# Fourteen chunks a batch turned in blocks, three block buffers, and rings of two

**Profile.** How to read it: one execution, slowest core, us unless ns; L and a number is a source line. 1 busy time by engine, 2 the same in 40 slices (tenths; PEclk the granted TensorE clock), 3 DMA queues, 4 the chain that set the end, 5 groups by cost and what they waited for, 6 DMA issues and landing times.

```text
span 2395.2 us, 71987 instructions
## 1 busy us (share of the span) xinstructions
PE 2310.2 (96%) x20691; PEld 2300.8 (96%) x20691; DVE 2145.0 (90%) x11285; ACT 2187.2 (91%) x6874; POOL 1227.4 (51%) x1241
## 2 busy tenths in 40 slices
PE   0699999999999999999999999999999999999998
PEld 0599999999999999999999999999999999999998
DVE  6899998999989998999989999899998999988887
ACT  0499999999999999999999999999999999999998
POOL 0155555555555555555555555555555555555555
PEclk9999999999999999999999999999999999999999
DMA  9799999999989999899998999989999899798996
GB/s 386 308 308 326 325 348 286 285 330 334 324 278 294 336 331 333 245 325 331 335 322 248 321 340 311 332 253 341 323 346 283 277 330 332 231 243 223 275 278 206
DMA packets 671632, 729.78 MB, mean 305 GB/s; under 512 B 527504, under 2 KB 527888, under 8 KB 671248
## 3 DMA queue, kind: packets, MB, share of 16 engines
q1 hardware_dynamic: 612928, 489.04, 69.3%
q10 hardware_dynamic: 58320, 236.15, 25.4%
HBM read 489.16 MB, written 235.93 MB: 303 GB/s over the span
## 4 chain that ended last, share of the span: by engine, by line
PE 95%; DVE 2%; DMA 2%; SPq 0%; issue 0%; POOL 0%; ACT 0%; POOLq 0%; DVEq 0%; ACTq 0%
PE mix_ps L662 34%; PE logit_ps L646 34%; PE turn_ps L655 16%; PE xT_ps L626 12%; DVE stats L446 2%; DMA slab<-in_x_dram 2%; SPq L248 0%; PE logit_ps L605 0%; PE logit_ps L612 0%; DVE shift_sb L497 0%; ACT y_sb L390 0%; PE logit_ps L599 0%; POOLq L80 0%; POOL x_sb L368 0%; POOL spread L344 0%
## 5 line engine op out<-in xcount | busy, mean ns | idle before, releaser
L368 POOL TENSOR_TENSOR x_sb<-x_sb,y_sb 128x384 f32<-128x384 f32 x960 | 962.7, 1003 | 842.7 <-ACT y_sb L390 842.7
L390 ACT ACTIVATE y_sb<-mix_ps,rsum 128x128 f32<-128x128 f32 x3600 | 1054.5, 369 | 62.0 <-DVE rsum L513 53.0
L497 DVE CUSTOM_DVE_ANT_0 shift_sb<-logit_ps,bias_sb 128x128 f32<-128x128 f32 x3600 | 895.3, 298 | 197.8 <-PE logit_ps L646 192.3
L662 PE MATMUL mix_ps<-pat_aug,prob_sb 128*128 128x129 f32 x7200 | 1003.3, 276 | 0.7 <-ACT prob_sb L403 0.7
L662 PEld LDWEIGHTS mix_ps<-pat_aug,prob_sb 128*128 128x128 f32 x7200 | 898.2, 192 | 2.2 <-ACT y_sb L390 0.6
L646 PE MATMUL logit_ps<-M_sb,xT_sb 128*128 128x128 f32 x5058 | 703.0, 275 | 0.0
L446 DVE BATCH_NORM_STATS2 stats<-slab 128x6 f32<-128x360 f32 x1280 | 651.3, 519 | 4.5 <-DMA slab<-in_x_dram 4.5
L646 PEld LDWEIGHTS logit_ps<-M_sb,xT_sb 128*128 128x128 f32 x5058 | 631.3, 192 | 0.0
L403 ACT ACTIVATE prob_sb<-turn_ps 128x384 f32<-128x384 f32 x1200 | 607.2, 506 | 1.4 <-PE turn_ps L655 1.4
L655 PE MATMUL turn_ps<-ident,shift_sb 128*128 128x128 f32 x3600 | 589.1, 273 | 0.0
L397 ACT ACTIVATE shift_sb<-shift_sb,low_sb 128x128 f32<-128x128 f32 x1200 | 484.1, 403 | 13.8 <-DVE low_sb L497 13.8
(11 more groups left out here) (55 smaller groups left out, 637.5 us busy)
## 6 DMA issues: line engine op xcount, KB each, us to landing
slab<-in_x_dram SPq DMA_DIRECT2D x400, 576.0 KB, 7.7
x_sb<-in_x_dram SPq DMA_DIRECT2D x320, 576.0 KB, 6.6
out_dram<-x_sb ACTq DMA_DIRECT2D x320, 576.0 KB, 5.7
out_dram<-slab ACTq DMA_DIRECT2D x80, 576.0 KB, 4.7
raw_sb<-in_x_dram SPq DMA_DIRECT2D x320, 144.0 KB, 6.4
slab<-in_x_dram SPq DMA_DIRECT2D x116, 144.0 KB, 5.6
Wk_sb<-in_L_conv_Wk_dram ACTq DMA_DIRECT2D x1, 64.0 KB, 4.3
pat_aug<-in_L_conv_pattern_dram ACTq DMA_DIRECT2D x1, 64.0 KB, 5.5
```

What stands on the lines that cost most here:

```text
L368: pool.tensor_tensor(group_columns(g), group_columns(g), y_sb[:, g % RING, :], ALU.add).then_inc(added, 1)
L390: last = act.activation(tile(y_sb, g % RING, t), tile(mix_ps, g % BANKS, t, C, W1), ACT.Copy, scale=rsum[:, g % RING, t:t + 1])
L497: last = dve.tensor_tensor_reduce(tile(shift_sb, g % RING, t), tile(logit_ps, g % BANKS, t), bias_sb[:, :], 1.0, HIGHEST, ALU.add, ALU.min ...
L662: last = pe.matmul(tile(mix_ps, g % BANKS, t, W1, W1), tile(prob_sb, g % RING, t), pat_aug[:, :], start=True, stop=True)
```

**Old kernel.**

| what | value |
|---|---|
| time, median of 3 | 2398.04 us (2397.41 to 2399.46) |
| profiled execution: its time, its span | 2397.09 us, 2395.2 us |
| TensorE busy | 2310.2 us, 96% |
| VectorE busy | 2145.0 us, 90% |
| ScalarE busy | 2187.2 us, 91% |
| GpSimd busy | 1227.4 us, 51% |
| chain that ended last | 95% TensorE, 2% VectorE, 2% DMA |
| DMA moved | 729.78 MB, mean 305 GB/s; 671,632 packets, 527,504 of them under 512 B |
| from issue to landing, median | x chunk 6.6 us, slab piece 7.7 us, a quarter of a block read 6.4 us, store from x_sb 5.7 us |
| granted TensorE clock, mean | 0.997 |

**Task.**

```python
# x: (8, 200, 288, 128) float32; pattern (128, 128), Wq, Wk (128, 128), bq, bk (128,)
xn = group_norm(x, 32 groups over rows, columns and 4 channels each)   # per batch
pat_k = pattern @ Wk.T + bk
qry = einsum('bnld,ed->bnle', xn, Wq) + bq
weight = softmax(einsum('kd,bnld->bnlk', pat_k, qry) / sqrt(128), axis=3)
out = x + einsum('bnlk,kd->bnld', weight, pattern)
```

**Patch.** In batches before the last, the chunks turned in blocks are listed in TURNED: 14 of a batch's 50, alternately three and four chunks apart, where before it was every fourth, 12. In the first batch, where only chunks from 16 on are turned so, it is 9 and not 8. The last batch keeps its own list. A third buffer takes block reads; they are issued nine chunks ahead, not ten, and a chunk's three transposes are two steps apart, not four. The rings of turned x, of probabilities and of results go from three buffers to two.

```diff
--- before.py
+++ after.py
@@ -25,14 +25,17 @@
 NG = 32
 EPS = 1e-5
 RING = 3
+DOUBLE = 2
 BANKS = 2
 
 
 
 BLOCK = 32
 BLOCKS = P // BLOCK
-RAWS, LAST_RAWS = 2, 6
-READ_LEAD = 10
+RAWS, LAST_RAWS = 3, 6
+READ_LEAD = 9
+
+TURNED = (1, 4, 8, 11, 15, 18, 22, 25, 29, 32, 36, 39, 43, 46)
 
 LAST_TURNED = (0, 2, 4)
 LAST_GROUPS = len(LAST_TURNED) * GROUP_CHUNK
@@ -64,7 +67,7 @@
     assert C == P and K == P
     tokens = H * W_
     assert tokens == P * CHUNKS * CHUNK_T
-    assert SLABS == 2 * SLAB_BUFS and XBUFS + RAWS == HELD
+    assert SLABS == 2 * SLAB_BUFS and XBUFS + RAWS >= HELD
     CW = C // NG
     W1 = C + 1
     inv_sqrt_d = float(C) ** -0.5
@@ -87,11 +90,11 @@
         slab = sb("slab", [P, SLAB_BUFS, SLAB_CHUNKS, CHUNK_T * C])
         x_sb = sb("x_sb", [P, XBUFS, CHUNK_T * C])
         raw_sb = sb("raw_sb", [P, RAWS, CHUNK_T * C])
-        xT_sb = sb("xT_sb", [P, RING, TILES * P])
+        xT_sb = sb("xT_sb", [P, DOUBLE, TILES * P])
         shift_sb = sb("shift_sb", [P, RING, TILES * K])
         low_sb = sb("low_sb", [P, RING])
-        prob_sb = sb("prob_sb", [P, RING, TILES * P])
-        y_sb = sb("y_sb", [P, RING, TILES * C])
+        prob_sb = sb("prob_sb", [P, DOUBLE, TILES * P])
+        y_sb = sb("y_sb", [P, DOUBLE, TILES * C])
         rsum = sb("rsum", [P, RING, TILES])
         ident = sb("ident", [P, P])
         mean_w = sb("mean_w", [P, P])
@@ -183,7 +186,7 @@
         def in_blocks(w):
 
             b, a = divmod(w, CHUNKS)
-            return w >= BLOCKS_FROM and (a % 5 in LAST_TURNED and a > 0 if b == B - 1 else a % 4 == 2)
+            return w >= BLOCKS_FROM and (a % 5 in LAST_TURNED and a > 0 if b == B - 1 else a in TURNED)
 
 
         by_blocks = [w for w in range(B * CHUNKS) if in_blocks(w)]
@@ -204,7 +207,7 @@
         def raw_reader(n):
 
             if n < RAWS:
-                return XBUFS + n
+                return XBUFS + n if XBUFS + n < HELD else -1
             if n < first_last:
                 return by_blocks[n - RAWS]
             return by_blocks[n - LAST_RAWS] if n >= first_last + LAST_RAWS else -1
@@ -212,7 +215,7 @@
         def turn_step(w, i):
 
             if w < (B - 1) * CHUNKS:
-                return w * GROUP_CHUNK + 4 * i - 10
+                return w * GROUP_CHUNK + 2 * i - 7
             e = (block_number[w] - first_last) * GROUP_CHUNK + i
             return (B - 1) * STEPS + 1 + e * 5 * GROUP_CHUNK // LAST_GROUPS
 
@@ -236,7 +239,7 @@
             if g in turned_at:
                 w, i = divmod(g, GROUP_CHUNK)
                 return raw_of(block_number[w])[:, i * TILES * P:(i + 1) * TILES * P]
-            return xT_sb[:, turn_number[g] % RING, :]
+            return xT_sb[:, turn_number[g] % DOUBLE, :]
 
         def tile(ap, buf, t, width=P, step=P):
             return ap[:, buf, t * step:t * step + width]
@@ -365,7 +368,7 @@
                     r = b * AGAIN + w % CHUNKS - HELD
                     pool.wait_ge(x_loaded[r % XBUFS], (r // XBUFS + 1) * 16)
                 wait_group(pool, scaled, g)
-                pool.tensor_tensor(group_columns(g), group_columns(g), y_sb[:, g % RING, :],
+                pool.tensor_tensor(group_columns(g), group_columns(g), y_sb[:, g % DOUBLE, :],
                                    ALU.add).then_inc(added, 1)
 
         @block.scalar
@@ -377,17 +380,17 @@
 
             def evacuate_x(g):
                 e = turn_number[g]
-                if e >= TURNED_AHEAD + RING:
-                    wait_group(act, logits_ready, by_steps[e - TURNED_AHEAD - RING])
+                if e >= TURNED_AHEAD + DOUBLE:
+                    wait_group(act, logits_ready, by_steps[e - TURNED_AHEAD - DOUBLE])
                 act.wait_ge(x_turned, e + 1)
                 act.activation(x_columns(g), xT_ps[:, e % BANKS, 0:TILES * P],
                                ACT.Copy).then_inc(x_cols, 1)
 
             def scale(g):
-                wait_group(act, added, g - RING)
+                wait_group(act, added, g - DOUBLE)
                 act.wait_ge(recips, g + 1)
                 for t in range(TILES):
-                    last = act.activation(tile(y_sb, g % RING, t), tile(mix_ps, g % BANKS, t, C, W1),
+                    last = act.activation(tile(y_sb, g % DOUBLE, t), tile(mix_ps, g % BANKS, t, C, W1),
                                           ACT.Copy, scale=rsum[:, g % RING, t:t + 1])
                 last.then_inc(scaled, 1)
 
@@ -398,9 +401,9 @@
                                scale=-1.0).then_inc(last_shifted, 1)
 
             def exponential(g):
-                wait_group(act, mixed, g - RING)
+                wait_group(act, mixed, g - DOUBLE)
                 act.wait_ge(logits_turned, g + 1)
-                act.activation(prob_sb[:, g % RING, :], turn_ps[:, g % BANKS, 0:TILES * P],
+                act.activation(prob_sb[:, g % DOUBLE, :], turn_ps[:, g % BANKS, 0:TILES * P],
                                ACT.Exp).then_inc(probs, 1)
 
             def store(w):
@@ -659,7 +662,7 @@
                 wait_group(pe, scaled, g - BANKS)
                 pe.wait_ge(probs, g + 1)
                 for t in range(TILES):
-                    last = pe.matmul(tile(mix_ps, g % BANKS, t, W1, W1), tile(prob_sb, g % RING, t), pat_aug[:, :],
+                    last = pe.matmul(tile(mix_ps, g % BANKS, t, W1, W1), tile(prob_sb, g % DOUBLE, t), pat_aug[:, :],
                                      start=True, stop=True)
                 last.then_inc(mixed, 1)
 
```

**After the run.** The kernel now needs 0.61% more time.

The kernel became slower: 2413.68 us (2409.39 to 2414.61, 4 runs) against 2398.47 us, ratio 1.0061, 95% interval 1.0049 to 1.0073, some 15 us.

What follows compares the result with a forecast made beforehand. TensorE was taken to bound the kernel: 2398 us less 13 us of skipped turns gives 2385 us, and 1 us allowed for short VectorE stalls gives 2386 us, range 2381 to 2401.

Steps and rivals of the forecast that it cites:

- the 13 us saved: On TensorE: 13 more chunks read in blocks, each saving 1.0 us, take 13 us off 2398 us.
- TensorE bounds, and a chunk in blocks saves 1.0 us of it: On TensorE, 95% of the chain of waits: a chunk in blocks skips three turns of 0.33 us, saving 1.0 us.
- VectorE and the rings of two have room: VectorE's 23 us a batch waiting for logits would absorb 3.6 us of transposes, leaving about 17; rings should wait little.
- The DMA engines would absorb 7.7 MB more: On the DMA engines: queued traffic from 13 chunks, 7.7 MB, should be absorbed and drained in the light stretch, share 0.85.
- A block read has about 9 us to spare, an x load about 16: Load timing: an x load's 29 us less 5.7 to store and 6.6 to land leaves about 16; a block read about 9.
- The strongest way to slower: each added chunk costs its bytes at the mean rate, 2423 us: DMA engines full in the dense stretch: 1.9 us a chunk at 305 GB/s, loads late, 2423 us; chance of slower 0.16.

**Why the prediction was wrong.**

The prediction was 2386 us, range 2381 to 2401; measured were 2413.68 us, against 2398.47 before. The main cause: the block reads of two more chunks a batch, each of 4 x 1,152 packets of 128 bytes and issued four in a row, held up the sync engine's queue, so that block reads and slab loads landed late and TensorE waited 19.8 us in place of 0.7; the half clock that came with the longer waits took some 7 us more, by an estimate. That outweighed the 13 us saved.

- **TensorE bounds, and a chunk in blocks saves 1.0 us of it.** Right. Steps with and without a turn stayed at 1.99 and 1.67 us, and with the block reads replaced by whole-row reads of the same bytes, and all else as changed, the kernel took 2385.54 us, 13 us less than before.
- **VectorE and the rings of two have room.** Right. With only the list of twelve chunks put back, rings of two and all, it took 2398.94 us, as before. The whole-row run has all the transposes of the change and no such loss.
- **The DMA engines would absorb 7.7 MB more.** Right for the bytes: the whole-row run moved the same 737.45 MB.
- **A block read has about 9 us to spare, an x load about 16.** The step on the block read failed. The spare time was taken as the lead less landings, and nothing was put for the issue itself, as if the sync queue handed over a transfer in no time. Over all block reads before the last batch, the four issues of one held the queue for a median of 9.9 us, and for up to 16.7 us (7.5 and 14.0 us before the change). From the landing of its last part to its first transpose a block read had a median of 5.4 us, and in one case 0.4 us, before the change; after it the median was 2.1 us, and nine reads were waited for. Chunks three apart leave nine steps, some 17 us by the steps' times, for the issues of one block read and the loads of three chunks. The slab loads, which stand in the same queue, had no term at all; the longest wait, 6.2 us of TensorE's, was for one. No x load was waited for. The trace of before showed that the issue takes time, and the queue's waits for stores, its idle time, fell from 937.7 to 569.3 us. The prediction read landing times and DMA shares, and not the time that the issuing queue stands in its issues.
- **The strongest way to slower: each added chunk costs its bytes at the mean rate, 2423 us.** That loads could come late was right, and the reason was not. The bytes cost nothing that the whole-row run shows, and the loss was a few waits of 1 to 6 us.

Lead and order share the loss. With the reads issued twelve chunks ahead and not nine, the kernel took 2399.48 us: no block read was late, but the slab loads behind them were (10.6 us). With the four transfers also issued one at a time between the other loads, it took 2390.35 us. The median issue of one was then 591 ns, against 1,530 ns in a row, but that of an x load was 1,686 ns, against 472: the queue still stood in its issues, in shorter pieces. Some 5 us more than with whole rows are left, and not all of that is traced. How much the number of packets and how much their scatter over the memory counts was not told apart.

The Trainium skill's page "Perfetto Trace Analysis", under "What "DMA-bound" means", counts an issuing engine whose sequencer track is solid with DMA slices as a bound of its own, and says that the slice is descriptor generation and not data movement. The trace has such a stretch: the sync queue was in block issues for 41 of the 56 us from 1743 to 1799 us. But fill alone was not the bound here: with the transfers one at a time, from twelve chunks ahead, the queue had as little idle time from 1640 to 1840 us (40.2 us of waits for stores against 49.7), and yet TensorE was idle for 0.4 us from 1600 to 1820 us and not for 3.5. As to the slice, the same transfer of 1,152 packets took from 590 to 12,460 ns to issue, so most of a long slice here was not work that the transfer needs each time.

**What to carry to other kernels.**

Where a transfer of many small packets is issued in the same queue as loads that must be in time, count its issue time, as the trace shows it behind a busy queue, against the lead of every load behind it; free DMA bandwidth and landing times do not show it. The idle time of the issuing queue (its waits for stores here) tells whether there is room, but not what a fuller queue will cost: with reads twelve chunks ahead it fell further, from 569.3 to 478.5 us, and the kernel took 14 us less. Nearer to it is the least time from a load's landing to its first use, 0.4 us for block reads here before the change. If such transfers are needed, put them one at a time between the other loads, and look for the landing that ends the few longest waits rather than at mean shares.

**What the runs showed of the hardware.**

- The issue of one transfer of 144 KB in 128-byte packets took 0.58 us at least and 12.46 us at most in the same kernel; in whole rows its median was 0.47 us. One at a time between other loads, the median was 0.59 us, but the median issue of a 576 KB x load rose from 0.47 to 1.69 us.
- With whole rows in place of the blocks before the last batch, 315,729 packets in all in place of 732,369 for the same bytes, the mean rate hardly changed (309 against 306 GB/s), but the sync queue's waits for stores went from 569.3 to 1427.6 us: the packets filled the queue's time, not the bandwidth.
- The granted clock was 0.91 to 0.83 in windows of 20 us with 1.6 to 6.2 us of TensorE's waits, and the work behind each wait took some 1.6 to 1.8 us longer, by an estimate. The length of the waits alone does not tell it: a window with 2.65 us of them, in four pieces, kept 1.00, and one with 1.6 us fell to 0.91.
